# A two-layer LSTM on eight cores: TensorE's order of X's and Y's recurrent products in the exact steps

## What was changed

In exact steps, the products that Y takes from X's high half move from a place right behind X's own to a place behind all of X's, and X's products from Y's high half move forward to where they stood. X's gates are announced before any of Y's products from a high half. Steps that are not exact keep their order.

```diff
@@ -794,17 +794,17 @@
                         wait(high_ready[X], j - a)
                         recur(X, j, X, 0, full)
                         if full:
-                            recur(Y, j, X, 0, full)
+                            wait(high_ready[Y], j - a)
+                            recur(X, j, Y, 0, full)
                             wait(low_ready[X], nlow)
                             recur(X, j, X, 1, full)
                             recur(Y, j, X, 1, full)
-                        wait(high_ready[Y], j - a)
-                        mm = recur(X, j, Y, 0, full)
-                        if full:
                             wait(low_ready[Y], nlow)
-                            mm = recur(X, j, Y, 1, full)
-                        mm.then_inc(input_ready[X], 1)
-                        if not full:
+                            recur(X, j, Y, 1, full).then_inc(input_ready[X], 1)
+                            recur(Y, j, X, 0, full)
+                        else:
+                            wait(high_ready[Y], j - a)
+                            recur(X, j, Y, 0, full).then_inc(input_ready[X], 1)
                             recur(Y, j, X, 0, full)
                         mm = recur(Y, j, Y, 0, full)
                         if full:
```

## The program it belongs to

```python
def step(carry, inp):              # one time step of a layer
    h, c = carry
    z_in, m = inp                  # z_in = x @ W + b, m = mask
    z = z_in + h @ U
    i, f, g, o = jnp.split(z, 4, axis=-1)
    i = jax.nn.sigmoid(i)
    f = jax.nn.sigmoid(f)
    g = jnp.tanh(g)
    o = jax.nn.sigmoid(o)
    c_new = f * c + i * g
    h_new = o * jnp.tanh(c_new)
    ...
x = _lstm_layer(inputs, mask, W0, U0, b0)    # 256 units
latent = _lstm_layer(x, mask, W1, U1, b1)    # 128 units

h = h + attn(layernorm(h))
h = h + ffn(layernorm(h))                    # 4 groups of 8 experts
```

## Where the time went without the edit

| | before |
|---|---|
| time, median of 3 runs | 1472.84 us |
| the profiled execution's own time | 1471.92 us |
| its span, slowest of 8 cores (core 1) | 1469.8 us |
| spans of the 8 cores | 1466.2 to 1469.8 us |
| mean granted TensorE clock, die 0 and die 1 | 0.953, 0.948 |
| TensorE busy over the span | 1297.8 us (88%), 33871 matmuls |
| TensorE busy, 400 to 500 us (exact steps without Z) | 84.8 of 100 us, 2642 matmuls |
| TensorE busy, 800 to 900 us (exact steps with Z) | 99.8 of 100 us, 3410 matmuls |
| VectorE busy over the span | 1209.2 us (82%) |
| ScalarE busy over the span | 994.2 us (68%) |

### One profiled run, no edit

How to read it: one execution, slowest core, us unless ns; L and a number is a source line. 1 busy time by engine, 2 the same in 40 slices (tenths; PEclk the granted TensorE clock), 3 DMA queues, 4 the chain that set the end, 5 groups by cost and what they waited for, 6 DMA issues and landing times. The chain is left out here.

```text
span 1469.8 us, 81565 instructions; the slowest of 8 cores (1466.2 to 1469.8 us)
## 1 busy us (share of the span) xinstructions
PE 1297.8 (88%) x33871; PEld 1239.5 (84%) x33871; DVE 1209.2 (82%) x6218; ACT 994.2 (68%) x4679; POOL 103.8 (7%) x238
## 2 busy tenths in 40 slices
PE   5588877588888899989999999999857999999998
PEld 4566656478888899989999999999746999999997
DVE  6599865489877788878888888888859999999998
ACT  4588865366645555545555555555449999999997
POOL 4133200000000000000000000000011111111100
PEclk9799875599999999989999999999969999999999
DMA  8200000222300000000000000000004000000000
GB/s 157 58 6 6 5 2 2 60 89 90 94 22 4 4 5 4 5 4 4 5 5 5 5 5 5 5 5 5 4 19 132 6 6 3 6 7 6 5 3 5
DMA packets 36731, 32.00 MB, mean 22 GB/s; under 512 B 3129, under 2 KB 31239, under 8 KB 36301
## 3 DMA queue, kind: packets, MB, share of 16 engines
q1 hardware_dynamic: 36350, 26.66, 7.2%
HBM read 25.70 MB, written 0.95 MB: 18 GB/s over the span
## 5 line engine op out<-in xcount | busy, mean ns | idle before, releaser
L758 PE MATMUL zX<-hist,u 128*128 128x64 f16 x5376 | 261.0, 194 | 39.3 <-DVE hist L961 34.2
L1423 ACT ACTIVATE hid<-pH,b1c 128x115 f32<-128x115 f32 x1024 | 274.3, 366 | 13.3 <-PE pH L1351 9.9
L758 PE MATMUL zY<-hist,u 128*128 128x64 f16 x5376 | 261.9, 193 | 0.0
L758 PEld LDWEIGHTS zX<-hist,u 128*128 128x128 f16 x5376 | 201.4, 98 | 50.1 <-DVE hist L961 44.6
L758 PEld LDWEIGHTS zY<-hist,u 128*128 128x128 f16 x5376 | 204.2, 98 | 0.0
L1600 DVE TENSOR_TENSOR hidp<-hid,hidp 128x460 f16<-128x460 f32 x256 | 161.6, 631 | 8.7 <-ACT hidp L1428 8.4
L758 PE MATMUL zZ<-hist,w 128*128 128x64 f16 x3720 | 147.6, 193 | 0.0
L758 PE MATMUL zX<-XN,w 128*128 128x64 f16 x2772 | 140.8, 194 | 3.6 <-issue 3.6
L758 PE MATMUL zY<-XN,w 128*128 128x64 f16 x2772 | 140.8, 194 | 0.0
L970 DVE TENSOR_TENSOR hist<-state,hist 128x64 f16<-128x64 f32 x599 | 132.6, 221 | 8.0 <-issue 0.3
L758 PE MATMUL zX<-RHS,bw 128*128 128x64 f16 x924 | 127.0, 194 | 10.1 <-issue 10.1
(11 more groups left out here) (229 smaller groups left out, 3694.8 us busy)
## 6 DMA issues: line engine op xcount, KB each, us to landing
stage<-in_L_ffn_W SPq DMA_DIRECT2D x32, 512.0 KB, 4.7
own<-x SPq DMA_DIRECT2D x115, 4.0 KB
room<-in_rows SPq DMA_DIRECT2D x2, 800.0 KB
room<-in_rows SPq DMA_DIRECT2D x4, 384.0 KB
stage<-in_L_attn_W SPq DMA_DIRECT2D x2, 512.0 KB, 7.8
stage<-in_L_attn_U SPq DMA_DIRECT2D x1, 1024.0 KB, 9.5
room<-in_patches SPq DMA_DIRECT2D x1, 612.5 KB
room<-in_rows SPq DMA_DIRECT2D x4, 128.0 KB
```

Source lines behind the costliest of these rows:

```text
L758: return pe.matmul(out, weights, moving, start=start, stop=stop, skip_group_check=True)
L1423: ins = nc.scalar.activation(hid[:, n % DEPTH, c, :], pH[n % DEPTH][:, c * TT:(c + 1) * TT], ACT.Relu, bias=b1c[:, n, c:c + 1])
```

## A guess before measuring

The recurrence was taken to bound steps without Z, and TensorE and the VectorE/ScalarE chain alike those with Z. 66 steps x 0.15 us = 10 us, plus nothing for 153 steps with Z, gave 1483 us (1479 to 1488).

## Timing with the edit

New time over old: 1.0087, so slower.

| | before | after |
|---|---|---|
| time, median | 1473.35 us (1472.84 in the first three runs) | 1486.92 us |
| ratio after / before | | 1.0087, 95% interval 1.0069 to 1.0105 |
| span of the profiled execution, slowest core | 1469.8 us | 1484.0 us |
| cores 0 to 7 | 1466.2 to 1469.8 us | 1476.9 to 1484.0 us |
| granted clock, die 0 and die 1 | 0.953, 0.948 | 0.951, 0.953 |

The ratio says 12.8 us more on 1472.84 us, with 10.2 to 15.5 us as the interval. Each median holds one run in which one die ran at a lower clock; the ratio leaves these runs out.

The account below looks back on a forecast made before the run.

Parts of the forecast that it names:

- A step of 3.02 us is set by the recurrence: First corrected pass, steps without Z: the recurrence sets 3.02 us; TensorE could issue the 80 products in about 2.3 us.
- X ready 0.1 us earlier: Steps without Z: X's sum finishes at 422.45, about 0.1 us earlier than before, a lead worth nothing.
- Y ready 0.15 us later: Steps without Z: Y's twenty products run until 423.03, making Y 0.15 us later and each step 0.15 us longer.
- Y's gates have 0.3 us of slack: Steps with Z: 0.3 us of slack before Y's forget product takes up a Y later by 0.15 to 0.2 us.
- TensorE, running slightly later, finds Y's high half there: Steps with Z: TensorE runs slightly later and meets Y's high half already there; nothing counted for these 153 steps.

## Looking back

### Why the prediction was right: the pause ahead of Y's high half costs the step

**The main cause.** In the exact steps without Z, the eight products that Y takes from X's high half are the only recurrent products whose inputs are there between X's own eight and the arrival of Y's high half. The change moved just these behind X's sum. TensorE now stands idle for about 0.16 us in each such step, Y's sum comes that much later, and the step goes from 3.02 to 3.18 us; over the 65 measured steps that is 196.5 to 206.9 us, 10.4 of the 12.8 us that the kernel lost (ratio 1.0087, interval 1.0069 to 1.0105), and 10.9 us over all 68 steps that this reaches. In the order of before, an earlier wait for Y's high half with no product moved brought the step to 3.12 us and the kernel to 1.0044 of before; the products of X just as early, but with the filler left in the pause, brought it to 2.96 us and 0.9966. With the new order in the steps without Z alone the kernel was at 1.0082, in the steps with Z alone at 0.9999. The projections for the next step need no state and could fill the pause as well; no run has tried that.

**A step of 3.02 us is set by the recurrence and not by TensorE's amount of work.** Right. The number of products is the same, ScalarE's and VectorE's busy times too (within 1.1 us), and the step followed the idle time in three sizes: 0.06 us less, 0.09 us more and 0.15 us more were counted, and 0.06 less, 0.10 more and 0.16 more were measured. The 29 ns for each product, weights loaded anew for each, is the trace's own (36 products in 1.06 us). The Trainium skill's page "TensorE: Matmul & The Clock Gate" has in "Back-to-back issue gap" a formula for the isolated gap between matmuls at full clock, by which an estimate for 64 columns is 64 / 2.4 + 2.5 = 29.2 ns. The trace has this value (granted clock 1.00 here, the 2.4 GHz level). The same section says that in a stream of weight load and matmul pairs the formula counts too little where the columns are few. The trace differs from that: each of the 36 products has a weight load of its own, and they still come 29 ns apart.

**X ready 0.1 us earlier is worth nothing, Y ready 0.15 us later is paid in full.** Right. X's gates did start earlier, 1.53 us after the start of the multiply that makes X's high half instead of 1.61, and Y's later, 2.12 instead of 1.95 us. VectorE has Y's forget product ahead of X's cell in its program, so X's cell waits for Y's gates. VectorE idles for Y's gates 0.2 us in each step (31 waits, 6.9 us in the 100 us from 310 us on), a wait that the trace of before does not have in that stretch. With X's gates announced eight products later, so that they start 0.24 us later, the step stayed at 3.18 us, so X's lead was not on the path. The Trainium skill's page "PSUM — Partial Sum Buffer", in "Engine vs sequencer instructions", has a rule that bears on this: the queues of ScalarE and VectorE are strictly first in, first out, and matmuls start and complete in program order. The trace agrees: VectorE starts X's cell at 426.24, behind Y's forget product (426.10), although X's own two products had ended 0.36 us before (425.66 + 0.22 = 425.88).

**Steps with Z take up the delay, as Y's gates have 0.3 us of slack and TensorE, running slightly later, finds Y's high half there.** Right. ScalarE starts Y's gates 0.62 us before VectorE takes them, before and after, and the step stays at 3.50 us. TensorE, busy with Z's products, begins X's 0.12 us after VectorE starts to make Y's high half (802.30 to 802.42), where before it began 0.04 us ahead of that (803.37, 803.41), and the pause is gone. One smaller slack was not in the prediction: Z's gates ended 0.24 us before VectorE took them and end 0.07 us before now, and over 300 us ScalarE waits 39.3 us for Z's sum instead of 23.6. The delay of 0.16 us fitted into this one too, with little to spare; that it would was not worked out ahead. With the new order in these steps alone the ratio was 0.9999 (0.9986 to 1.0012).

**The size.** 10 us were forecast and 12.8 measured; the interval of 10.2 to 15.5 just leaves 10 out. The steps without Z gave 10.9 us, for the 10 that were counted: 0.16 for 0.15 us each, and 68 steps for 66, as step 75 has no Z either and step 76, in which Z joins, is longer too. The other 2 us stand in the steps with Z, 136.7 to 137.1 us for 39 of them (0.16 us of it is step 76) and 397.6 to 399.3 us for 113. Nothing shows that they come from the new order there: with the old order in the steps with Z they were 137.0 and 399.3 us as well, and with the new order in them 137.6 and 398.3 us. They are single steps of 3.6 to 4.1 us instead of 3.50. Some of these stand at the same step on all cores, before and after. The others differ from core to core: the trace of before has 21 of them on the eight cores together (0.5 us for each core), that of the changed kernel 69 (2.1 us). But the traces of the two kernels that keep the old order with Z, the one with the new order only without Z and the one with the earlier wait, have 57 and 62. So the trace of before had few, and such steps are as frequent without the new order; what makes them stays open, and there is one trace of each kernel. The slowest core of the changed kernel also had one gap of 2.09 us near 417 us, in the steps without Z, for which the trace shows no releaser: that step took 5.53 us and the next, which began at a granted clock of 0.50, 3.49. One core had such a gap at the same step with X's gates announced later (2.1 us) and with the pause filled (2.6 us), so the change is not needed for it. What makes it stays open. Since the metric is the slowest of eight cores, such gaps move it by a microsecond or two.

### What to carry to other kernels

Where one engine takes its products in a fixed order and their inputs arrive one after the other, what counts is that it always has something that may be done now: put products whose inputs are there into the gap before an input that is still on its way, even if they belong to the less urgent sum. Before giving one of two interleaved chains the lead, follow the next engines' order: if the leader's next result stands behind the follower's in a first-in, first-out queue, it is the follower's time that counts. A pause in a stream of overlapping matmuls that is shorter than one of them does not show as idle time in a list of waits, and counts as busy (TensorE's busy time rose by 10.4 us here with the same 33871 matmuls): compare the length of a group with its number of products times the distance of a dense group (0.92 against 0.75 us for twenty).

### What the runs showed of the hardware

A step made of five engine-to-engine hand-overs carries a delay of 0.06 to 0.16 us through to its end to about 0.01 us, in either direction, by the median of the 65 steps (-0.06, +0.10 and +0.16 us, for -0.06, +0.09 and +0.15 counted). A high half that VectorE starts to write is met by the first matmul 0.28 to 0.29 us later (423.67 to 423.95), 0.05 us after the write of 0.23 us has ended, in each of the kernels above. After the gap of 2.09 us in which TensorE had no matmul, its granted clock from 418.8 to 420.4 us was 0.50, the 1.2 GHz level, and products of 64 columns came 53 ns apart (four from 418.89 to 419.10, where four take 0.12 us at the granted clock of 1.00).
